# The first image's second convolution step on TensorE, with diagonal matrices

### Which function is being tuned?

```python
def conv(x, dw_weight, pw_weight, pw_bias):
    h = depthwise_3x3(x, dw_weight, padding=1)
    h = gelu(h)
    maps = einsum('bchw,oc->bohw', h, pw_weight) + pw_bias
    maps = maps.reshape(B, 8, C, H, W)
    out = 0
    for i, (dx, dy) in enumerate(OFFSETS8):
        out = out + maps[:, i] * (roll(x, shift=(dy, dx)) - x)
    return out
x = x + conv(group_norm(x, G=32), dw_weight, pw_weight, pw_bias)
```

### Which lines change?

Step 1 of the first image is computed by TensorE: GpSimd builds nine 128 x 128 diagonal matrices of the depthwise weights of the second channel half, and each tap is one float32 matmul of 448 columns, accumulated in the banks of step 1, first tile 0 and then tile 1. Seven matmuls into an unused bank stand before them. Step 0 gets an input buffer and banks of its own. VectorE makes steps 0 and 2. Step 1's GELU, cast and remainder are made per tile, and GpSimd's second field difference comes after the remainders. The matrices, step 0's input and step 1's result lie in `products`, which is free until VectorE's first kept product.

```diff
--- before.py
+++ after.py
@@ -92,6 +92,11 @@
 
         products = sb("products", [P, 5, 2, PX])
 
+        spare = products[:].rearrange("p a s x -> p (a s x)")
+        diag = spare[:, 0:TAPS * P].rearrange("p (t m) -> p t m", m=P)
+        first_xn = spare[:, 4 * PX:4 * PX + XROWS * WP].rearrange("p (r c) -> p r c", c=WP)
+        first_hid = products[:, 4]
+
         GX_ALL = HALVES * GXR * GXW
         fields = sb("fields", [P, GX_ALL + HALVES * GYR * GYW])
         gx = fields[:, 0:GX_ALL].rearrange("p (g r c) -> p g r c", g=HALVES, c=GXW)
@@ -139,8 +144,12 @@
         def conv_of(n, c):
 
 
-            b = 2 if isinstance(n, int) and c == 1 else CONV_BANK
+            b = 4 if c == 0 else 2 if c == 1 else CONV_BANK
             return psum[:, b:b + 2, 0:PX]
+
+        def xn_of(c):
+
+            return first_xn if c == 0 else xn[c % 2]
 
         def maps(q):
 
@@ -201,6 +210,11 @@
         stat = sem("stat")
         scales = sem("scales")
         wraps = sem("wraps")
+        diag_s = sem("diag_s")
+        first_conv = sem("first_conv")
+        first_gelu = sem("first_gelu")
+        first_hhi = sem("first_hhi")
+        first_lo = sem("first_lo")
         field_s = sem("field_s")
         xn_s = sem("xn_s")
         start_s = sem("start_s")
@@ -231,7 +245,7 @@
         MEASURES = HALVES * HALF_STEPS
         STAT = 11
         SCALES = 3
-        CONSTS = 5
+        CONSTS = 6
         PB_SUMS = 5
         FIRST = SLICES + 2 + 2 * (SLICES - 1)
 
@@ -311,6 +325,7 @@
             nc.gpsimd.memset(moments[:], 0.0).then_inc(consts, 1)
             for i in range(2):
                 nc.gpsimd.memset(xn[i][:], 0.0).then_inc(consts, 1)
+            nc.gpsimd.memset(first_xn, 0.0).then_inc(consts, 1)
             pool.sem_inc(added_s, ADD0)
             pool.wait_ge(consts, CONSTS)
 
@@ -318,6 +333,10 @@
                 for c in range(SLICES):
                     pool.wait_ge(first_in[g][c], 16)
                     nc.gpsimd.tensor_copy(rows_of(0, g, c), first[:, g, c]).then_inc(x_in[0][g], 16 // SLICES)
+
+            pool.wait_ge(small_in, 32)
+            nc.gpsimd.affine_select(diag, window(dw_f[:, 1, 0:1], [[1, TAPS], [0, P]]), pattern=[[0, TAPS], [1, P]],
+                                    compare_op=ALU.is_equal, fill=0.0, base=0, channel_multiplier=-1).then_inc(diag_s, 1)
 
             def norm_scales(j, par):
 
@@ -409,10 +428,26 @@
             nc.gpsimd.tensor_tensor(w_lo[:], w_raw, w_hi[:].bitcast(F32), ALU.subtract).then_inc(w_lo_s, 1)
 
             pool.wait_ge(first_s, FIRST)
-            for axis in range(2):
-                differences(0, 0, axis)
-            split_h(0, 0)
-            split_h(0, 1)
+            differences(0, 0, 0)
+
+            def first_split(c, t, done):
+
+                h = hid if c == 0 else first_hid
+                if c == 0:
+                    pool.wait_ge(hhi_s, 1)
+                elif t == 0:
+                    pool.wait_ge(first_hhi, 1)
+                else:
+                    pool.wait_ge(hhi_s, 2)
+                slot = H_SLOT[c]
+                nc.gpsimd.tensor_tensor(hlo[:, slot, t], h[:, t], hhi[:, slot, t].bitcast(F32),
+                                        ALU.subtract).then_inc(done, 1)
+
+            first_split(1, 0, first_lo)
+            first_split(0, 0, first_lo)
+            first_split(0, 1, hlo_s)
+            first_split(1, 1, hlo_s)
+            differences(0, 0, 1)
 
             def body(n0, b0, last):
                 for nl in range(STEPS):
@@ -542,7 +577,7 @@
 
 
                 ip, s, g, t = step_of(c)
-                to, v = xn[c % 2], xpad[ip]
+                to, v = xn_of(c), xpad[ip]
                 if s == 0:
                     act.wait_ge(scales, b0 * SCALES + ((c // CSTEPS) * SCALES + SCALES - 1))
                 if s == SINGLE:
@@ -567,9 +602,9 @@
                 ip, s, g, t = step_of(c)
                 conv = conv_of(n0, c)
                 act.wait_ge(xn_s, upto(XN_OF, b0, c + 1))
-                if c >= 2:
-
-                    act.wait_ge(gelu_s, n0 + (c if c > 2 else 1))
+                if c > 2:
+
+                    act.wait_ge(gelu_s, n0 + c)
                 if s == SINGLE:
                     for g in range(HALVES):
                         nc.scalar.activation(conv[:, g, :].rearrange("p (r c) -> p r c", c=W),
@@ -577,7 +612,7 @@
                                              scale=dw_f[:, g, CENTER:CENTER + 1]).then_inc(start_s, 1)
                     return
                 nc.scalar.activation(conv.rearrange("p a (r c) -> p a r c", c=W),
-                                     xn[c % 2][:, 1:1 + 2 * ROWS, 1:1 + W].rearrange("p (a r) c -> p a r c", a=2),
+                                     xn_of(c)[:, 1:1 + 2 * ROWS, 1:1 + W].rearrange("p (a r) c -> p a r c", a=2),
                                      ACT.Copy, scale=dw_f[:, g, CENTER:CENTER + 1]).then_inc(start_s, 1)
 
             def gelu(n0, b0, c):
@@ -623,15 +658,26 @@
             wrap(0, 0)
 
             act.wait_ge(small_in, 32)
-            for c in range(2):
-                normalise(0, c)
-                start_conv(0, 0, c)
-            gelu(0, 0, 0)
+            def first_gelu_of(t, done):
+
+                act.wait_ge(first_conv, t + 1)
+                nc.scalar.activation(first_hid[:, t], conv_of(0, 1)[:, t, :], ACT.Gelu).then_inc(done, 1)
+
+            normalise(0, 0)
+            normalise(0, 1)
+            start_conv(0, 0, 0)
+            act.wait_ge(start_s, 1)
+            act.sem_inc(start_s, 1)
             normalise(0, 2)
             start_conv(0, 0, 2)
+            first_gelu_of(0, first_gelu)
+            act.wait_ge(first_gelu, 1)
+            nc.scalar.copy(hhi[:, H_SLOT[1], 0], first_hid[:, 0]).then_inc(first_hhi, 1)
+            gelu(0, 0, 0)
             split_h_hi(0, 0)
-            gelu(0, 0, 1)
-            split_h_hi(0, 1)
+            first_gelu_of(1, gelu_s)
+            act.wait_ge(gelu_s, 2)
+            nc.scalar.copy(hhi[:, H_SLOT[1], 1], first_hid[:, 1]).then_inc(hhi_s, 1)
             normalise(0, 3)
 
             def body(n0, b0, last):
@@ -827,7 +873,7 @@
                     dve.wait_ge(tap_s, upto(TAPS_OF, b0, c) + j)
                 d = conv.rearrange("p a (r c) -> p a r c", c=W)
                 nc.vector.scalar_tensor_tensor(
-                    d, xn[c % 2][:, ky:ky + 2 * ROWS, kx:kx + W].rearrange("p (a r) c -> p a r c", a=2),
+                    d, xn_of(c)[:, ky:ky + 2 * ROWS, kx:kx + W].rearrange("p (a r) c -> p a r c", a=2),
                     dw_f[:, g, TAPS_DVE[j]:TAPS_DVE[j] + 1], d, ALU.mult, ALU.add).then_inc(tap_s, 1)
 
             def measure_first():
@@ -879,9 +925,13 @@
             nc.vector.tensor_copy(w_hi[:], w_raw).then_inc(w_hi_s, 1)
 
             dve.sem_inc(prod_s, PROD0)
-            for c in range(3):
-                for j in range(NT):
-                    tap(0, 0, c, j)
+            for j in range(NT):
+                tap(0, 0, 0, j)
+            dve.wait_ge(tap_s, NT)
+            dve.sem_inc(tap_s, NT)
+            for j in range(NT):
+                tap(0, 0, 2, j)
+            dve.wait_ge(hlo_s, 2)
 
             stats = iter(())
 
@@ -955,6 +1005,7 @@
         @block.tensor
         def _(pe):
 
+            WARM = 7
             HALVED_FIRST = (0, 2, 0, 2)
             HALVED = (4, 3, 0, 2)
 
@@ -967,7 +1018,15 @@
 
 
                 pe.wait_ge(prod_s, n0 * UNITS + (q - MAP_GROUPS + 1 + PROD0))
-                if u == 0 and wanted:
+                first = n0 + nl == 0
+                if first and u == 0:
+                    pe.wait_ge(hhi_s, 1)
+                    pe.wait_ge(first_hhi, 1)
+                elif first and u == 1:
+                    pe.wait_ge(hhi_s, need)
+                elif n0 + nl == 1 and u == 0:
+                    pe.wait_ge(hlo_s, 2)
+                elif u == 0 and wanted:
                     pe.wait_ge(hhi_s, n0 + need)
                 for side in range(2):
                     d, g = unit_map(u, side)
@@ -976,7 +1035,10 @@
                     steps += [(w_hi, hlo, kk) for kk in range(HALVES)]
                     for s, (w, h, kk) in enumerate(steps):
                         if u == 0 and side == 0 and s == 2 * HALVES and wanted:
-                            pe.wait_ge(hlo_s, n0 + need)
+                            if first:
+                                pe.wait_ge(first_lo, 2)
+                            else:
+                                pe.wait_ge(hlo_s, n0 + need)
                         cuts = (0, PX)
                         if (t, u, side, s) == HALVED or (n0 + nl, u, side, s) == HALVED_FIRST:
                             cuts = (0, PX // 2, PX)
@@ -986,6 +1048,23 @@
                                                     start=s == 0, stop=s == len(steps) - 1)
                     last.then_inc(maps_s, 1)
 
+            def first_steps():
+
+                pe.wait_ge(diag_s, 1)
+                pe.wait_ge(x_in[0][1], 16)
+                for _warm in range(WARM):
```

(12 more changed lines are left out.)

### What does the profiler show before the change?

The page is one execution under the profiler, slowest core; times in us unless marked ns, Lnnn a source line. Parts: engine busy times, 40 slices in busy tenths (PEclk is TensorE's granted clock), DMA queues, the critical chain, the costliest instruction groups (busy, mean ns, idle before and its releaser), DMA issues.

```text
span 2205.6 us, 28738 instructions
## 1 busy us (share of the span) xinstructions
PE 2153.6 (98%) x10769; PEld 2020.6 (92%) x10769; DVE 2061.3 (93%) x2234; ACT 1838.8 (83%) x2762; POOL 1981.2 (90%) x860
## 2 busy tenths in 40 slices
PE   1999999999999999999999999999999999999998
PEld 1999999999999999999999999999999999999998
DVE  8999999999999999999999999999999999999995
ACT  5979889798888988889788897988879888898775
POOL 5799999899989999899998998999989999999986
PEclk9999999999999999999999999999999999999999
DMA  6245264443725337254362644536354372643424
GB/s 175 56 80 130 47 113 100 89 104 51 148 61 105 93 63 159 34 109 101 69 141 35 124 94 83 116 51 124 86 93 100 59 159 43 109 99 52 101 34 75
DMA packets 47083, 202.13 MB, mean 92 GB/s; under 512 B 3040, under 2 KB 7136, under 8 KB 45664
## 3 DMA queue, kind: packets, MB, share of 16 engines
q0 software_dynamic: 30192, 94.97, 26.5%
q1 hardware_dynamic: 16752, 105.34, 18.5%
HBM read 104.88 MB, written 146.80 MB: 114 GB/s over the span
## 4 chain that ended last, share of the span: by engine, by line
PE 97%; DVE 2%; DMA 0%; POOL 0%; issue 0%; ACT 0%; SPq 0%; POOLq 0%; DVEq 0%
PE psum L984 97%; DVE psum L829 1%; DMA acc<-x 0%; DVE acc L784 0%; DVE psum L722 0%; POOL hlo L337 0%; DVE fields L852 0%; DVE part_sums L839 0%; SPq L273 0%; POOLq L69 0%; POOL products L452 0%; DVE fields L849 0%; POOL products L449 0%; ACT hhi L594 0%; ACT hid L589 0%
## 5 line engine op out<-in xcount | busy, mean ns | idle before, releaser
L607 ACT ACTIVATE psum<-psum,bias,rstd 128x448 f32<-128x448 f32 x1792 | 1199.8, 694 | 326.8 <-PE psum L984 321.6
L984 PE MATMUL psum<-hhi,w_hi 128*128 128x448 f32 x3601 | 1300.3, 362 | 45.7 <-ACT hhi L594 45.7
L368 POOL TENSOR_TENSOR acc<-acc,products 128x896 f32<-128x896 f32 x333 | 1165.8, 3501 | 160.8 <-DVE products L722 150.0
L984 PE MATMUL psum<-hhi,w_lo 128*128 128x448 f32 x3584 | 1300.0, 363 | 0.0
L984 PE MATMUL psum<-hlo,w_hi 128*128 128x448 f32 x3584 | 1008.7, 363 | 0.3 <-POOL hlo L337 0.3
L829 DVE SCALAR_TENSOR_TENSOR psum<-xn,dw_f,psum 128x896 f32<-128x896 f32 x768 | 881.5, 1148 | 72.4 <-ACT psum L579 66.7
L984 PEld LDWEIGHTS psum<-hhi,w_hi 128*128 128x128 f32 x3601 | 676.6, 188 | 90.1 <-issue 45.7
L984 PEld LDWEIGHTS psum<-hlo,w_hi 128*128 128x128 f32 x3584 | 673.3, 188 | 44.6 <-POOL hlo L337 0.9
L984 PEld LDWEIGHTS psum<-hhi,w_lo 128*128 128x128 f32 x3584 | 673.5, 188 | 43.8
L722 DVE TENSOR_TENSOR products<-psum,fields 128x896 f32<-128x896 f32 x556 | 602.0, 1083 | 14.6 <-ACT psum L607 11.1
L337 POOL TENSOR_TENSOR hlo<-hid,hhi 128x896 fp32r<-128x896 f32 x112 | 264.7, 2363 | 12.5 <-ACT hhi L594 12.5
(11 more groups left out here) (72 smaller groups left out, 451.3 us busy)
## 6 DMA issues: line engine op xcount, KB each, us to landing
out<-acc POOLq DMA_DIRECT2D x96, 896.0 KB, 7.7
out<-x SPq DMA_DIRECT2D x16, 3136.0 KB, 12.6
xpad<-x SPq DMA_DIRECT2D x30, 1568.0 KB, 14.8
out<-acc POOLq DMA_DIRECT2D x15, 448.0 KB, 5.6
acc<-x SPq DMA_DIRECT2D x4, 784.0 KB, 7.2
xpad<-pw_t SPq DMA_DIRECT2D x1, 2048.0 KB, 12.2
out<-products SPq DMA_DIRECT2D x2, 224.0 KB, 2.0
dw_f<-dw SPq DMA_DIRECT2D x1, 9.0 KB, 8.2
```

Source lines behind the costliest of these rows:

```text
L368: nc.gpsimd.tensor_tensor(a, a, p, ALU.add).then_inc(added_s, 1)
L607: nc.scalar.activation(m, m, ACT.Identity, bias=bias[ip][:, g, d:d + 1], scale=rstd[ip][:, g:g + 1]).then_inc(biased_s, 1)
L984: last = nc.tensor.matmul(maps(n0 * UNITS + q)[:, side, x0:x1], w[:, kk, col:col + P], h_part(h, t, nl, kk)[:, x0:x1], start=s == 0, stop= ...
```

### How long did it take before?

| what | value |
|---|---|
| time, median of 3 | 2207.03 us (2206.64 to 2207.1) |
| the profiled execution | 2207.42 us, its span 2205.6 us |
| PE busy | 2153.6 us (98%), 10769 matmuls |
| DVE busy | 2061.3 us (93%) |
| ACT busy | 1838.8 us (83%) |
| POOL busy | 1981.2 us (90%) |
| chain that ended last | PE 97%, DVE 2% |

### What did the forecast say?

TensorE was taken to bound the kernel once the maps begin; they start 9.9 us earlier (38.4 instead of 48.3), less some tenths for GpSimd and ScalarE, so 9.6 us saved: 2197.4 us, between 2195.6 and 2201.0.

### Did it help?

The kernel needs nearly the same time, 0.45% less.

The kernel takes 2197.03 us, the median of 5 runs (2196.8 to 2198.6), against 2207.10 us in the same session before: 10.07 us less, a ratio of 0.9955 with a 95% interval of 0.9944 to 0.9966 (7.5 to 12.4 us less). The profiled execution took 2198.5 us with a span of 2196.7 us, 8.9 us less than the span before. The five runs lie at two levels: three at 2196.8 to 2197.0 us and two, the profiled one among them, at 2198.5 to 2198.6 us.

What follows compares the result with a forecast made beforehand.

Steps and rivals of the forecast that it cites:

- TensorE bounds the kernel once the maps begin: TensorE holds 97% of the last chain, a matmul every 0.20 us from the maps on; 9.6 us kept to the end.
- Step 0 ends at 34.3 us: Start-up on VectorE: eight taps of 1.18 us from 24.9; GELU and cast, 0.9 us each, end at 36.2.
- A full-precision diagonal matmul: Step 1 on TensorE: one costs four half-products, 0.80 us; 18 from about 23.9 take 14.4 us, to 38.3.
- The seven warm-up matmuls keep the clock high: Ahead of step 1 on TensorE: with the clock high, the maps begin at about 38.4 us instead of 48.3.
- The later field difference and ScalarE's extra order: GpSimd's second field difference and ScalarE's order at start-up: may cost some tenths of the 9.9 us, leaving 9.6.
- VectorE's first product moves 9.2 us: VectorE's first product moves from 52.98 to 43.8 us; with 1.4 us to spare before TensorE's fourth unit, it permits 10.6.
- The slower side: Diagonal matmuls at the slower clock, 1.5 us each, end at 51 us; time about 2210 us; chance of slower 0.04.
- The forecast began the maps at full clock: First maps on TensorE: the old start counted as 48.3 us in effect, not 45.74, the new as about 38.4.

### Why was the prediction right, and where it was off?

The cause of the 10.07 us (2207.10 to 2197.03 us) is that TensorE made step 1 of the convolution while VectorE made step 0, so that the first map waits for eight of VectorE's taps instead of sixteen. The maps begin in effect (the start of the first map matmul at full clock, less 0.20 us for each before it) at 39.3 us in place of 48.3, and the rest of the kernel keeps its length, 2157.3 against 2157.4 us. This is 8.9 us between the profiled executions; the medians differ by 10.07, mostly because the profiled execution of the change is one of its two runs at the upper of two levels of time. With step 1 given back to VectorE and all else of the change kept, the kernel took 2207.42 us against 2207.49 before: the whole gain was gone. That run also left TensorE idle until the first map, and of the gain about 1.1 us are the clock, as the kernel before with TensorE kept occupied shows (below).

- *TensorE bounds the kernel once the maps begin, so what is saved ahead of them is kept to the end.* Right. In the six other kernels traced the effective start plus 2157.3 us gives the span within 0.4 us. That TensorE's own busy time grew by 20.4 us cost nothing, since it lay in time when TensorE had been idle.
- *Step 0 ends at 34.3 us, its GELU and cast at 36.2.* Right: its eight taps run from 24.95 to 34.44, the cast ends at 36.37.
- *A full-precision diagonal matmul costs four of the kernel's half-products, 0.80 us.* Nearly right. Each is two records of 0.376 us at full clock, 0.75 in all; 18 of them are 13.5 us and not 14.4. At full clock throughout, with ten warm-ups, 13.3 us passed from the first of them to the first map matmul. The Trainium skill ("FP8 and Floating Point Precision", TensorE Precision Notes) says that true FP32 takes four passes; the 0.75 us, some four times the 0.187 of a pass of 448 columns at 2.4 GHz, agrees.
- *The seven warm-up matmuls keep the clock high.* In the profiled execution this step missed. They end at 21.6 us, TensorE is idle for 2.3 us, and then the granted clock falls: 0.83 from 23.9 to 25.4 us and 0.50, that is 1.2 GHz, from there to 28.3, at a cost of about 1.7 us. The first warm-up matmuls took 0.75 us a record and the later ones 0.376. The Trainium skill ("TensorE: Matmul & The Clock Gate", What's actually happening) says that the throttled state is the default and activity releases it; these two durations agree. The miss and the 0.9 to 1.1 us too much for the diagonal matmuls nearly cancel, which is luck: they end at 38.9 us, where 38.3 was forecast. Three of the five runs were 1.5 to 1.7 us faster than the profiled one, which would fit a clock that stayed high; no trace of them is kept, so this is not shown.
- What the warm-up is worth differs between trace and times. In the traces, the kernel without warm-up starts the maps at 39.3 us like the one with seven (its step 1 happened to begin 0.28 us earlier), and ten, which leave only 0.57 us of the gap, start them 1.9 us earlier. In the medians, each against the kernel before of its session, seven gained 10.07 us, ten 9.96 and none 7.73.
- *The later field difference and ScalarE's extra order cost some tenths, so 9.6 us and not 9.9.* No run measures them alone; behind the start of the maps nothing was lost, 2157.4 us against 2157.3.
- *VectorE's first product moves 9.2 us and so permits 10.6 us of gain.* Nearly right: it starts at 44.00, 9.0 earlier. It is a real second limit: when the maps begin in effect at 37.4, TensorE's weight loads wait 0.34 us for it.
- *The slower side: the diagonal matmuls run at half clock to 51 us, and the time is about 2210.* It did not come. Even without warm-up they are at full speed after 4.4 us of work, and the kernel took 2199.76 us.
- The forecast began the maps at full clock and did not price that part by itself. It is the smaller one: the kernel before with TensorE kept occupied until the first map took 2205.99 us against 2207.09, and its maps began in effect at 46.7 us in place of 48.3.
- Giving TensorE fewer taps brought nothing: with five of nine on it the kernel took 2198.57 us. Step 0's cast at 36.4 us and the remainder `hlo` (what the cast rounded off) at 38.1 stand close behind, and after the idle time before them come 3.2 us at a granted clock of 0.50.

What stays open: why the times after the change lie at two levels, 2196.8 to 2197.0 and 2198.5 to 2198.6 us. The profiled run, of the upper one, has the 0.50 stretch, and its 1.7 us are of the right size. But with ten warm-ups one run of five was still at 2199.47 us with a mean clock of 1.0, so that stretch is not shown to be the only cause.

### What carries over to other kernels?

When one engine bounds a kernel from some moment on, look at what runs ahead of that moment: idle time of the bounding engine there is free, even for work that it does badly (9 x 0.75 = 6.8 us for one tile of a depthwise step). Then reckon the start from all chains that meet in it, here the casts, the remainder and the first product, because the nearest of them stood within 1 to 3 us of TensorE's own part and bound how much can be won. Judge a warm-up by the times of several runs and not by one trace: here the traces with none and with seven matmuls begin the maps at the same time, and yet the medians are 2.3 us apart, each held against the kernel before of its session.

### What did the hardware show that was not expected?

- The granted clock fell after short idle times of TensorE: idle for 2.3 us and busy again from 23.95, it was at 0.83 over 23.9 to 25.4 and at 0.50 from there to 28.3; idle for 3.1 us in the five-tap kernel and busy from 36.4, at 0.50 from 38.1. Each time the first matmuls after the pause still ran at full speed; in the second case another wait, of 0.70 us, came before the fall. New work did not stop it, and did not cause it: with step 1 left to VectorE, where the warm-ups ended at 21.4 us and no matmul followed, the clock read 0.77 over 23.9 to 25.4 and 0.50 from 25.4 on.
- In the kernel without warm-up the windows give a granted clock of 1.00 from 23.7 us on, while the weight loads are 0.75 us apart until 28.05. The first maps of the kernel before, 0.37 us apart, stand at 1.00 too, while the same spacing reads 0.51 in the changed kernel with step 1 on VectorE. At the start of an execution the spacing tells the clock, the row does not.
- GpSimd's making of the diagonal matrices (12.89 to 14.10 us) overlaps VectorE's subtraction of the mean, which takes 1.47 us where it took 1.04 before; that subtraction is on the way to the first tap. It took 1.47 or 1.48 us in the traced kernels that make the matrices, and 1.04 in the two that do not. The Trainium skill ("SBUF — State Buffer", SBUF: two separate sides) says that VectorE in its two-port modes and GpSimd exclude each other on a shared port pair for a whole instruction; here 0.43 us were lost for 0.65 us of overlap, so not all of it, and no run moved the matrices away from the subtraction. That the port pair is the cause is not shown.
